# Recurrence decay, direction totals and attention output bank of a two-block AdaLN / attention / MoE kernel

## The chip, the cores and the metric

The kernel runs on one NeuronCore of a Trainium2 chip. The metric is the device time of one execution in microseconds (us). Five engines run their own instruction streams and meet through semaphores: TensorE (PE in the views; PEld is its weight load), VectorE (DVE), ScalarE (ACT), GpSimd (POOL) and SyncE (SP), which here issues all DMAs. SBUF is the working memory, PSUM holds TensorE's results in 8 banks of 512 float32 columns per partition.

## The reference

Shapes: x and f are 4 samples x 256 tokens x 256 channels, float32. Two blocks, each with a bidirectional recurrence (WKV) in front:

```
ek, ekv   = exp(min(f, 30)), exp(min(f, 30)) * f
forward   : a_t = a_{t-1} * decay + ekv_t        b_t = b_{t-1} * decay + ek_t
backward  : the same from the last token to the first
euk       = exp(min(u + f, 30))
num, den  = nf + nb - ekv + euk * f ,  df + db - ek + euk
hidden    = sigmoid(x) * num / max(den, 1e-8) * (0.8 + 0.2 * tf)
decay     = exp(-exp(w)) * (0.5 + 0.5 * tf)      tf = sigmoid(sum(cond)), one per sample

x = x + attention(hidden with w1, u1)            # 16 heads of 16, softmax over 256 keys, output projection
x = x + ffn(hidden with w2, u2)                  # 64 experts of 64, top 6 in 4 of 8 groups, plus a shared expert; relu squared
```

The second block's recurrence takes its gate from the x that attention has updated, but its num and den depend on f alone. So both num/den pairs of a sample can be computed together.

## The kernel before

Channels lie on partitions (two chunks of 128), tokens along the free axis. The kernel has two parts.

**Attention part, up to about 200 us.** It goes through the 4 samples, with the recurrences worked two samples ahead. For sample b:

- `clips(b)` (L710, VectorE) writes the clipped inputs, `exponentials(b)` (L496, ScalarE) turns them into ek, the two euk and exp(-x), and a logarithm.
- `products(b)` (L397, GpSimd) makes ekv, and the correction terms euk - ek and (euk - ek) * f for both blocks: five instructions of 128x512.
- `scans(b, back, first, last)` (L740, VectorE) runs the recurrences, one instruction of 128x256 each at L756: forward and backward, ek and ekv, two blocks, two chunks, 16 per sample, 64 in all. One input is ek or ekv in SBUF, the other the decay, a single column broadcast along the tokens. The decay, 4 columns for each of 4 samples, lies in PSUM bank 5 (L94), written by four instructions at the start.
- `sums` (L410, GpSimd) adds the correction terms to the forward results; for sample 0 VectorE does it in `first_sums`. `totals` (L424, GpSimd) adds forward and backward results to num and den of both blocks, four 128x512 additions per sample; for sample 0 VectorE does it in `first_totals`. `clamp_den` (L768, VectorE) applies the 1e-8.
- The quotient goes over logarithms: `log_den` (ScalarE), `add_logs1` (L437, GpSimd), `reciprocal1` (ScalarE), `hidden1` (L785, VectorE), then the projections on TensorE.
- q and k are each split in two roundings, stored to DRAM and loaded back in a stacked layout (SP's queue), which the scores need. `maximum` (L816, VectorE) takes the row maxima of `scores`; `shifted_scores` gives the scores again, transposed and shifted; `probabilities` (L533, ScalarE) exponentiates them; `values` (L1178, TensorE) multiplies four heads at a time with v into PSUM bank 4, and `evacuate_o` (L541, ScalarE) copies that to SBUF (L546). Bank 4 is the only one, so `values` waits each time for the copy before.

The order on each engine is written out by hand: VectorE's at L977 to L1059, GpSimd's at L450 to L470, ScalarE's at L611 to L668, TensorE's at L1288 to L1332. The second block's gate, router and gate weights of sample b - 1 are woven in between.

**Feed-forward part, from about 198 us.** 34 tiles of 128 expert channels go over two halves of the tokens, 68 units. TensorE's 12 matmuls of 128x512 per unit pace it; GpSimd squares (L475), VectorE gates, rounds and splits (L975, L1068, L1073). It starts when the last `values` is done.

Of the kernel before, what the change touches and what calls it, by code (L numbers as in the profile page):

```python
# [17 lines left out]
P = 128  # L18
B, S, C = 4, 256, 256
TOK = B * S  # L20
KC = C // P
# [35 lines left out]
def bass_adaln_attn_ffn(nc, xT, fT, cond, vecs, w_in, w_out, gate_w, bv, gate_bias, tiles, out):  # L57
# [5 lines left out]
    with ExitStack() as ctx:  # L63
# [27 lines left out]
        cfac = sb("cfac", [P, B])  # L91
        dexp = sb("dexp", [P, 2 * KC])
        dbase = sb("dbase", [P, 2 * KC])
        decay = ps[:, 5, 0:2 * KC * B].rearrange("p (n b) -> p n b", b=B)  # L94

        clip = sb("clip", [P, 4, KC, S])
        gkv = clip[:, 0:2]
# [112 lines left out]
        def bank_t(n):  # L210
            return ps[:, 2 + n % 2, :].rearrange("p (t q) -> p t q", t=QT)

        def bank_o():
            return ps[:, 4, 0:S]


        jobs = [("q", 0), ("k", 0), ("v", 0)]
# [169 lines left out]
        @block.gpsimd  # L387
        def _(pool):
            g = nc.gpsimd

            g.memset(ident[:], 0.0).then_inc(pool_const, 1)
            pool.wait_ge(pool_const, 1)
            g.affine_select(out=ident[:], in_=ident[:], compare_op=ALU.not_equal, fill=1.0, base=0,
                            pattern=[[-1, P]], channel_multiplier=1).then_inc(ident_ready, 1)
            g.memset(unity[:], 1.0).then_inc(unity_ready, 1)

            def products(b):  # L397
                f = f_sb[:, :, tok(b)]
                pool.wait_ge(ld_f[b], 16)
                pool.wait_ge(ex_ready, 4 * b + 3)  # L400
                if b > 0:
                    pool.wait_ge(bwd_ready, 8 * b)
                g.tensor_tensor(ekv[:], ex[:, 0], f, ALU.mult).then_inc(pool_pre, 1)
                for n in range(2):
                    g.tensor_tensor(gk[:, n], gk[:, n], ex[:, 0], ALU.subtract).then_inc(pool_pre, 1)
                for n in range(2):
                    pool.wait_ge(pool_pre, 5 * b + 2 + n)
                    g.tensor_tensor(gkv[:, n], gk[:, n], f, ALU.mult).then_inc(pool_pre, 1)

            def sums(b, first, last):  # L410

                for i in range(first, last):
                    n = i % 2
                    if i < 2:
                        pool.wait_ge(pool_pre, 5 * b + 2 + n)
                        pool.wait_ge(fwd_ready, 8 * b + 2 * n + 2)
                        row, term = 2 + n, gk
                    else:
                        pool.wait_ge(pool_pre, 5 * b + 4 + n)
                        pool.wait_ge(fwd_ready, 8 * b + 4 + 2 * n + 2)  # L420
                        row, term = n, gkv
                    g.tensor_tensor(scan[:, row], scan[:, row], term[:, n], ALU.add).then_inc(esum_ready, 1)

            def totals(b, which):  # L424

                if which == 1:
                    pool.wait_ge(hid1_ready, b)
                    if b > 2:
                        pool.wait_ge(hid2_ready, b - 2)
                dst = ((num1[:], num2[:, b % 3]), (den1[:], den2[:, b % 3]))[which]  # L430
                for n in range(2):
                    pool.wait_ge(esum_ready, 4 * b + 2 * (1 - which) + n + 1)
                    pool.wait_ge(bwd_ready, 8 * b + 4 * (1 - which) + 2 * n + 2)
                    row = 2 * which + n
                    g.tensor_tensor(dst[n], scan[:, row], scan[:, 4 + row], ALU.add).then_inc(numden_ready, 1)

            def add_logs1(b):  # L437
                pool.wait_ge(ln1_ready, 2 * (b + 1))
                g.tensor_tensor(den1[:], den1[:], ex[:, 3], ALU.add).then_inc(lnsum1_ready, 1)

            def add_logs2(b):
                pool.wait_ge(lne2_ready, 2 * (b + 1))
                g.tensor_tensor(den2[:, b % 3], den2[:, b % 3], ex2[:], ALU.add).then_inc(lnsum2_ready, 1)

            def split_hidden(b):
                pool.wait_ge(hid_hi_ready, b + 1)
                g.tensor_tensor(hid_lo[:, :, tok(b)], hid2[:], hid_hi[:, :, tok(b)].bitcast(F32),
                                ALU.subtract).then_inc(hid_lo_ready, 1)

            products(0)  # L450
            products(1)
            sums(1, 0, 4)
            totals(1, 1)
            totals(1, 0)
            add_logs1(1)
            for b in range(B):
                if b + 2 < B:
                    products(b + 2)
                    sums(b + 2, 0, 2)
                if b > 0:  # L460
                    add_logs2(b - 1)
                if b + 2 < B:
                    sums(b + 2, 2, 4)
                if b + 2 < B:
                    totals(b + 2, 1)
                if b > 0:
                    split_hidden(b - 1)
                if b + 2 < B:
                    totals(b + 2, 0)
                    add_logs1(b + 2)  # L470

            def square(n, k):

                pool.wait_ge(relu_ready, n + 1)
                g.tensor_tensor(sq[:, k], relu[:, k], relu[:, k], ALU.mult).then_inc(sq_ready, 1)  # L475

            square(0, 0)
            square(1, 1)
            with pool.Fori(1, NT) as i:
                for k in range(2):  # L480
                    pool.wait_ge(act_ready, 2 * i + k - 1)
                    square(2 * i + k, k)

        @block.scalar
        def _(sc):
# [55 lines left out]
            def evacuate_o(b, grp):  # L541
                sc.wait_ge(pv_ready, 4 * b + grp + 1)
                if b > 0:
                    n = job_no[("ot", b - 1, 1)]
                    sc.wait_ge(misc_full[n % 2], n // 2 + 1)
                a.activation(o_raw[:, grp], bank_o(), ACT.Copy).then_inc(o_raw_ready, 1)  # L546

            def evacuate_o_ch(b):
                job_wait(sc, ("oc", b))
# [150 lines left out]
        def _(dve):  # L700
# [55 lines left out]
                    v.tensor_tensor_scan(dst, decay[:, n * KC + c, b:b + 1].broadcast_to([P, S]), src, 0.0,  # L756
                                         ALU.mult, ALU.add).then_inc((fwd_ready, bwd_ready)[back], 1)

            def first_totals(which):

                dst = ((num1[:], num2[:, 0]), (den1[:], den2[:, 0]))[which]
                for n in range(2):
                    dve.wait_ge(esum_ready, 2 * (1 - which) + n + 1)
                    dve.wait_ge(bwd_ready, 4 * (1 - which) + 2 * n + 2)
                    row = 2 * which + n
                    TT(dst[n], scan[:, row], scan[:, 4 + row], ALU.add).then_inc(numden_ready, 1)

            def clamp_den(b):  # L768

                for n, dst in enumerate((den1[:], den2[:, b % 3])):  # L770
                    dve.wait_ge(numden_ready, 4 * b + 1 + n)
                    v.tensor_scalar(dst, dst, 1e-8, None, ALU.max).then_inc(den_ready, 1)

            def first_sums(which):
                for n in range(2):
# [28 lines left out]
            def add_v_bias(b):  # L804
                job = ("v", b)
                job_wait(dve, job)
                for t in range(QT):
                    if b > 1 and t == 0:
                        dve.wait_ge(pv_ready, 4 * (b - 1))
                    src = job_bank(job)[:, t * C:(t + 1) * C].rearrange("p (h d) -> p h d", d=HD)  # L810
                    TT(v_aug[:, b % 2, t, :, 0:HD], src, bvb[:].rearrange("p (h d) -> p h d", d=HD),
                       ALU.add).then_inc(v_ready, 1)
                dve.wait_ge(v_ready, QT * (b + 1))
                dve.sem_inc(job_free(job), 1)
# [163 lines left out]
            scans(0, 1, 0, 4)  # L978
            scans(0, 0, 4, 8)
            first_sums(1)  # L980
            first_totals(1)
            clamp_den(0)
            scans(0, 1, 4, 8)
            first_sums(0)
            first_totals(0)
            first_logs()
            hidden1(0)
            clips(1)
# [4 lines left out]
            split_qk(0, 1)  # L993
            scans(1, 1, 4, 8)
            add_v_bias(0)
            clips(2)
            clamp_den(1)
            route_last = iter(())
            for b in range(B):
                nxt, nxt2 = b + 1 < B, b + 2 < B  # L1000
# [51 lines left out]
                    hidden2(b - 1)  # L1052
                if nxt2:
                    scans(b + 2, 1, 6, 8)
                if b + 3 < B:
                    clips(b + 3)
                if nxt2:
                    clamp_den(b + 2)
                route_last = router(b - 1) if b > 0 else iter(())  # L1059

            def gated(n, k, s, turns):
# [68 lines left out]
        def _(pe):  # L1130
# [46 lines left out]

            def values(b, grp):  # L1178

                if 4 * b + grp > 0:  # L1180
                    pe.wait_ge(o_raw_ready, 4 * b + grp)
                pe.wait_ge(v_ready, QT * (b + 1))
                pe.wait_ge(prob_ready, H * b + 4 * grp + 4)
                for kt in range(QT):
                    for j in range(4):
                        h = 4 * grp + j
                        last = mm(bank_o()[32 * j:32 * j + 32, :], v_aug[:, b % 2, kt, h, :],  # L1187
                                  prob[:, (H * b + h) % PRING, kt, :], start=(kt == 0), stop=(kt == QT - 1))
                last.then_inc(pv_ready, 1)

# [225 lines left out]
```

## Time and profile before

| | before |
|---|---|
| median of 3 runs | 408.75 us (408.5 to 410.7) |
| profiled execution | 408.75 us |
| its span in the trace | 406.9 us |
| TensorE matmul busy | 317.8 us (78%) |
| VectorE busy | 319.8 us (79%) |
| ScalarE busy | 201.4 us (49%) |
| GpSimd busy | 142.0 us (35%) |

Times in the views are us from the start of the span. A row of a timeline joins neighbouring instructions of one line; its second column is the stretch that they cover, and the bracket at its end is the engine's idle time before it and what ended it. The difference of 1.85 us between the profiled execution's own time and its span lies around the span.

### The profile page before, as it was taken

The numbers are of one execution on the slowest core, as the hardware profiler recorded it, in microseconds if no ns is written. First come the engines' busy times: TensorE is split into PE (matmuls) and PEld (weight loads), VectorE is DVE, ScalarE is ACT, GpSimd is POOL, SyncE is SP. The second block draws the span as 40 slices with busy tenths as digits, with TensorE's granted clock in tenths as the row PEclk, the third lists the DMA queues.
The fourth block names the chain that finished last, engine by engine and source line by source line (L and its number), as shares of the span: only waits on it lengthen the run. The fifth ranks groups of instructions, "written<-read, shape, count | busy, mean of one in ns | idle before, by whom it ended". The sixth has DMA issues, their size and how long they took to land.

```text
span 406.9 us, 6015 instructions
## 1 busy us (share of the span) xinstructions
PE 317.8 (78%) x1552; PEld 245.4 (60%) x1552; DVE 319.8 (79%) x613; ACT 201.4 (49%) x373; POOL 142.0 (35%) x128
## 2 busy tenths in 40 slices
PE   0043388378946897877897897999999999999994
PEld 0032266165735575555575675888888888888882
DVE  6989888857888476786467997888888988888883
ACT  4131216172634255466465554666666666666651
POOL 1519683662073002002223333343344343344331
PEclk9999559658965897796899999999999999999999
DMA  5965907801660077200443555466556555666641
GB/s 173 165 169 153 156 2 187 126 2 54 150 112 2 27 167 121 93 19 10 131 155 111 157 166 190 141 197 191 187 188 192 182 196 192 184 191 192 189 145 52
DMA packets 33055, 55.09 MB, mean 135 GB/s; under 512 B 5207, under 2 KB 13831, under 8 KB 32011
## 3 DMA queue, kind: packets, MB, share of 16 engines
q1 hardware_dynamic: 33034, 54.85, 50.6%
q8 instruction: 9, 0.15, 0.2%
q14 instruction: 12, 0.09, 0.1%
HBM read 47.55 MB, written 5.52 MB: 130 GB/s over the span
## 4 chain that ended last, share of the span: by engine, by line
PE 54%; DVE 26%; issue 6%; ACT 5%; DMA 5%; POOL 2%; SPq 1%; DVEq 0%; ACTq 0%; POOLq 0%
DVE scan L756 7%; PE ps L1272 6%; PE ps L1274 6%; PE ps L1283 6%; PE ps L1273 6%; PE ps L1285 6%; PE ps L1284 6%; PE ps L1187 4%; DVE mx L822 4%; PE ps L1155 3%; PE ps L1144 3%; DMA k_st<-qk_split 3%; DVE q_st L975 2%; DVE scan L1068 2%; PE ps L1174 2%
## 5 line engine op out<-in xcount | busy, mean ns | idle before, releaser
L475 POOL TENSOR_TENSOR scan<-scan 128x512 f32<-128x512 f32 x68 | 73.3, 1078 | 137.5 <-ACT scan L602 135.7
L1073 DVE TENSOR_TENSOR qk_lo<-scan,qk_hi 128x512 fp32r<-128x512 f32 x68 | 69.3, 1019 | 30.6 <-ACT qk_hi L609 30.6
L602 ACT ACTIVATE scan<-ps 128x512 f32<-128x512 f32 x68 | 40.7, 599 | 49.1 <-PE ps L1274 48.9
L1283 PE MATMUL ps<-qk_hi,k_st 128*128 128x512 f32 x136 | 54.4, 400 | 4.5 <-DVE qk_lo L1073 4.3
L822 DVE TENSOR_REDUCE mx<-ps 128x2 f32<-128x512 f32 x64 | 42.3, 682 | 17.1 <-PE ps L1155 15.8
L1272 PE MATMUL ps<-hid_hi,k_st 128*128 128x512 f32 x136 | 54.1, 398 | 2.0 <-DVE q_st L975 2.0
L595 ACT ACTIVATE k_st<-clip 128x512 fp32r<-128x512 f32 x68 | 42.8, 631 | 24.4 <-PE ps L1285 24.4
L1274 PE MATMUL ps<-hid_hi,q_st 128*128 128x512 f32 x136 | 53.8, 395 | 0.0
L1273 PE MATMUL ps<-hid_lo,k_st 128*128 128x512 f32 x136 | 53.4, 393 | 0.0
L1285 PE MATMUL ps<-qk_hi,q_st 128*128 128x512 f32 x136 | 53.3, 392 | 0.0
L1284 PE MATMUL ps<-qk_lo,k_st 128*128 128x512 f32 x136 | 53.3, 392 | 0.0
L1155 PE MATMUL ps<-k_st,q_st 96*128 96x256 f32 x128 | 34.9, 396 | 22.9 <-DMA k_st<-qk_split 21.2
L975 DVE TENSOR_TENSOR q_st<-clip,k_st 128x512 fp32r<-128x512 f32 x68 | 48.6, 716 | 1.7 <-ACT k_st L595 1.7
L539 ACT ACTIVATE prob<-ps 128x512 f32<-128x512 f32 x64 | 36.6, 593 | 23.2 <-PE ps L1174 22.7
L1068 DVE TENSOR_TENSOR scan<-scan,ex 128x512 f32<-128x512 f32 x68 | 46.1, 679 | 0.2 <-DVE o_tok L842 0.2
L1155 PEld LDWEIGHTS ps<-k_st,q_st 96*128 96x128 f32 x128 | 26.9, 274 | 30.1 <-issue 13.7
L609 ACT ACTIVATE qk_hi<-scan 128x512 fp32r<-128x512 f32 x68 | 42.5, 624 | 2.8 <-DVE scan L1068 2.6
L1174 PE MATMUL ps<-q_st,k_st 98*128 98x256 f32 x128 | 34.6, 366 | 10.3 <-ACT prob L539 9.9
L1144 PE MATMUL ps<-hid,wi 128*128 128x256 f32 x64 | 19.2, 457 | 25.9 <-DVE hid L790 25.9
L1174 PEld LDWEIGHTS ps<-q_st,k_st 98*128 98x128 f32 x128 | 25.3, 241 | 16.4 <-ACT prob L539 12.0
L1283 PEld LDWEIGHTS ps<-qk_hi,k_st 128*128 128x128 f32 x136 | 25.5, 188 | 14.5 <-DVE qk_lo L1073 8.2
L1144 PEld LDWEIGHTS ps<-hid,wi 128*128 128x128 f32 x64 | 14.3, 233 | 29.0 <-issue 26.7
(120 smaller groups left out, 473.7 us busy)
## 6 DMA issues: line engine op xcount, KB each, us to landing
clip<-in_tiles SPq DMA_DIRECT2D x68, 256.0 KB, 3.0
ex<-gates SPq DMA_DIRECT2D x136, 128.0 KB, 2.9
q_st<-qk_split SPq DMA_DIRECT2D x16, 256.0 KB, 4.8
k_st<-qk_split SPq DMA_DIRECT2D x32, 128.0 KB, 5.6
qk_split<-qk_hi SPq DMA_DIRECT2D x8, 256.0 KB, 2.2
qk_split<-qk_lo SPq DMA_DIRECT2D x8, 256.0 KB, 2.2
f_sb<-in_fT SPq DMA_DIRECT2D x4, 256.0 KB, 11.0
x_sb<-in_xT SPq DMA_DIRECT2D x4, 256.0 KB, 9.9
```

What stands on the lines that cost most here:

```text
L475: g.tensor_tensor(sq[:, k], relu[:, k], relu[:, k], ALU.mult).then_inc(sq_ready, 1)
L822: v.tensor_reduce(mx[:, b % 2, h], bank_s(n), AX_X, ALU.max).then_inc(max_ready, 1)
L975: TT(t_lo[:, k], raw[:, k], t_hi[:, k].bitcast(F32), ALU.subtract).then_inc(t_lo_ready, 1)
L1073: TT(act_lo[:, k], act[:, k], act_hi[:, k].bitcast(F32), ALU.subtract).then_inc(act_lo_ready, 1)
L1155: last = mm(bank_s(n)[:, qt], q_st[0:MAXROW, slot(b, h // HB), h % HB, qt * P:(qt + 1) * P], k_st[0:MAXROW, slot(b, h // HB), h % HB, :], ...
L1174: last = mm(bank_t(n)[:, kt], k_st[0:MAXROW + 2, slot(b, h // HB), h % HB, kt * P:(kt + 1) * P], q_st[0:MAXROW + 2, slot(b, h // HB), h % ...
L1272: mm(bank_h(k), w_hi, x_hi, start=(c == 0), stop=False)
L1273: mm(bank_h(k), w_hi, x_lo, start=False, stop=False)
L1274: last = mm(bank_h(k), w_lo, x_hi, start=False, stop=(c == KC - 1))
L1283: mm(acc, w_hi, act_hi[:, k], start=first, stop=False, skip_group_check=True)
L1284: mm(acc, w_hi, act_lo[:, k], start=False, stop=False, skip_group_check=True)
L1285: last = mm(acc, w_lo, act_hi[:, k], start=False, stop=final, skip_group_check=True)
```

## The change

1. `decay` becomes an SBUF tensor. Bank 5 comes free.
2. The output bank alternates between 4 and 5 by group. `values` of group n waits for the copy of group n - 2.
3. `totals` on GpSimd goes, and so do `first_totals` and `clamp_den` on VectorE. One function `num_den(b, which)` on VectorE does the additions of all four samples; with `which` = 1 (the denominators) it also clamps, at once. It is called for sample 1 before and after `clips(2)`, and for samples 2 and 3 between the last recurrences and the next clips.

```
-        decay = ps[:, 5, 0:2 * KC * B].rearrange("p (n b) -> p n b", b=B)
+        decay = sb("decay", [P, 2 * KC, B])
...
-        def bank_o():
-            return ps[:, 4, 0:S]
+        def bank_o(n):
+            return ps[:, 4 + n % 2, 0:S]
...
-            def totals(b, which):
-
-                if which == 1:
-                    pool.wait_ge(hid1_ready, b)
-                    if b > 2:
-                        pool.wait_ge(hid2_ready, b - 2)
-                dst = ((num1[:], num2[:, b % 3]), (den1[:], den2[:, b % 3]))[which]
-                for n in range(2):
-                    pool.wait_ge(esum_ready, 4 * b + 2 * (1 - which) + n + 1)
-                    pool.wait_ge(bwd_ready, 8 * b + 4 * (1 - which) + 2 * n + 2)
-                    row = 2 * which + n
-                    g.tensor_tensor(dst[n], scan[:, row], scan[:, 4 + row], ALU.add).then_inc(numden_ready, 1)
...
-            totals(1, 1)
-            totals(1, 0)
             add_logs1(1)
...
-                if b + 2 < B:
-                    totals(b + 2, 1)
                 if b > 0:
                     split_hidden(b - 1)
                 if b + 2 < B:
-                    totals(b + 2, 0)
                     add_logs1(b + 2)
...
+            def num_den(b, which):
+
+                if b > 0:
+                    dve.wait_ge(hid1_ready, b)
+                if b > 2:
+                    dve.wait_ge(hid2_ready, b - 2)
+                dst = ((num1[:], num2[:, b % 3]), (den1[:], den2[:, b % 3]))
                 for n in range(2):
...
+                    dve.wait_ge(esum_ready, 4 * b + 2 * (1 - which) + n + 1)
+                    dve.wait_ge(bwd_ready, 8 * b + 4 * (1 - which) + 2 * n + 2)
                     row = 2 * which + n
...
+                    TT(dst[which][n], scan[:, row], scan[:, 4 + row], ALU.add).then_inc(numden_ready, 1)
+                if which == 1:
+                    for n in range(2):
+                        dve.wait_ge(numden_ready, 4 * b + 1 + n)
+                        v.tensor_scalar(dst[1][n], dst[1][n], 1e-8, None, ALU.max).then_inc(den_ready, 1)
...
             add_v_bias(0)
+            num_den(1, 1)
             clips(2)
-            clamp_den(1)
+            num_den(1, 0)
...
                     scans(b + 2, 1, 6, 8)
+                    num_den(b + 2, 1)
+                    num_den(b + 2, 0)
                 if b + 3 < B:
                     clips(b + 3)
-                if nxt2:
-                    clamp_den(b + 2)
...
-                if 4 * b + grp > 0:
-                    pe.wait_ge(o_raw_ready, 4 * b + grp)
+                if 4 * b + grp > 1:
+                    pe.wait_ge(o_raw_ready, 4 * b + grp - 1)
```

## Rows read from the trace of the kernel before

**Rows 1.** The page's chain that ended last, its shares by line.
```profile
DVE scan L756 7%; PE ps L1272 6%; PE ps L1274 6%; PE ps L1283 6%; PE ps L1273 6%; PE ps L1285 6%; PE ps L1284 6%; PE ps L1187 4%; DVE mx L822 4%; PE ps L1155 3%; PE ps L1144 3%; DMA k_st<-qk_split 3%; DVE q_st L975 2%; DVE scan L1068 2%; PE ps L1174 2%
```

**Rows 2.** That chain in order of time, 25 to 60 us: start, length, what.
```profile
28.28 2.88 DVE scan L756 x5
...
36.40 0.78 DVE qk_lo L798 x2
...
40.67 6.05 DMA k_st<-qk_split
...
46.85 0.78 PE ps L1155 x2
```

**Rows 3.** Timeline of GpSimd, 0 to 200 us.
```profile
9.81 1.26 POOL L403 TENSOR_TENSOR ekv<-ex,f_sb 128x512 f32<-128x512 f32 x1 [7.43 <-ACT ex L503]
...
13.47 2.49 POOL L408 TENSOR_TENSOR clip<-ex,f_sb 128x512 f32<-128x512 f32 x2
29.32 1.27 POOL L403 TENSOR_TENSOR ekv<-ex,f_sb 128x512 f32<-128x512 f32 x1 [13.36 <-ACT ex L503]
...
37.88 2.50 POOL L422 TENSOR_TENSOR scan<-scan,clip 128x512 f32<-128x512 f32 x2
...
87.23 2.97 POOL L408 TENSOR_TENSOR clip<-ex,f_sb 128x512 f32<-128x512 f32 x2
97.40 2.49 POOL L422 TENSOR_TENSOR scan<-scan,ex 128x512 f32<-128x512 f32 x2 [7.20 <-DVE scan L756]
...
113.13 2.50 POOL L422 TENSOR_TENSOR scan<-scan,clip 128x512 f32<-128x512 f32 x2
...
121.84 2.50 POOL L435 TENSOR_TENSOR num<-scan 128x512 f32<-128x512 f32 x2
124.30 1.26 POOL L439 TENSOR_TENSOR den<-den,ex 128x512 f32<-128x512 f32 x1
```

**Rows 4.** Timeline of VectorE, 8 to 130 us.
```profile
8.72 4.75 DVE L756 TENSOR_TENSOR_SCAN scan<-ps,ex 128x256 f32<-128x256 f32 x8 [0.77 <-ACT ex L503]
...
26.02 1.13 DVE L719 TENSOR_SCALAR clip<-f_sb,vec 128x256 f32<-128x256 f32 x4
...
72.68 2.40 DVE L756 TENSOR_TENSOR_SCAN scan<-ps,ekv 128x256 f32<-128x256 f32 x4
...
99.14 0.88 DVE L798 SCALAR_TENSOR_TENSOR qk_lo<-ps,vec,qk_hi 128x256 fp32r<-128x256 f32 x2 [0.73 <-ACT qk_hi L523]
```

**Rows 5.** Instructions of one line: ns min/median/max (L756, L822).
```profile
L756 DVE TENSOR_TENSOR_SCAN scan<-ps,ex x32: 660/664/691, 8.7 to 113.2; 128x256 f32<-128x256 f32 x32
L756 DVE TENSOR_TENSOR_SCAN scan<-ps,ekv x32: 655/662/691, 13.4 to 116.7; 128x256 f32<-128x256 f32 x32
...
L822 DVE TENSOR_REDUCE mx<-ps x64: 621/682/693, 47.7 to 177.2; 128x2 f32<-128x512 f32 x64
```

**Rows 6.** Lines L790, L772, L766; then timelines of VectorE and GpSimd at 254.
```profile
L790 DVE SCALAR_TENSOR_TENSOR hid<-num,cfac,den x4: 743/762/1217, 25.0 to 129.9; 128x512 f32<-128x512 f32 x4
...
L772 DVE TENSOR_SCALAR den<-den x8: 411/414/1467, 18.2 to 119.0; 128x512 f32<-128x512 f32 x8
...
L766 DVE TENSOR_TENSOR num<-scan x2: 676/676/677, 22.4 to 23.0; 128x512 f32<-128x512 f32 x2
...
254.05 1.11 DVE L1073 TENSOR_TENSOR qk_lo<-scan,qk_hi 128x512 fp32r<-128x512 f32 x1 [1.12 <-ACT qk_hi L609]
...
253.58 1.04 POOL L475 TENSOR_TENSOR scan<-scan 128x512 f32<-128x512 f32 x1 [4.22 <-ACT scan L602]
```

**Rows 7.** Timeline of ScalarE, 24 to 205 us.
```profile
81.77 2.17 ACT L503 ACTIVATE ex<-clip 128x512 f32<-128x512 f32 x4
...
125.59 0.63 ACT L513 ACTIVATE den<-den 128x512 f32<-128x512 f32 x1 [4.89 <-POOL den L439]
```

**Rows 8.** Timeline of TensorE, 24 to 205 us.
```profile
79.48 1.94 PE L1187 MATMUL ps<-prob,v_aug 128*32 128x256 f32 x16 [3.36 <-ACT o_raw L546]
...
195.67 1.93 PE L1187 MATMUL ps<-prob,v_aug 128*32 128x256 f32 x16 [0.48 <-ACT o_raw L546]
```

More of the change, by code:

```diff
@@ L545, in evacuate_o @@
                     sc.wait_ge(misc_full[n % 2], n // 2 + 1)
-                a.activation(o_raw[:, grp], bank_o(), ACT.Copy).then_inc(o_raw_ready, 1)
+                a.activation(o_raw[:, grp], bank_o(4 * b + grp), ACT.Copy).then_inc(o_raw_ready, 1)
             def evacuate_o_ch(b):
@@ L757, in scans @@
                                          ALU.mult, ALU.add).then_inc((fwd_ready, bwd_ready)[back], 1)
-            def first_totals(which):
-                dst = ((num1[:], num2[:, 0]), (den1[:], den2[:, 0]))[which]
+            def num_den(b, which):
[4 more added lines that the diff above has]
+                dst = ((num1[:], num2[:, b % 3]), (den1[:], den2[:, b % 3]))
                 for n in range(2):
-                    dve.wait_ge(esum_ready, 2 * (1 - which) + n + 1)
-                    dve.wait_ge(bwd_ready, 4 * (1 - which) + 2 * n + 2)
+                    dve.wait_ge(esum_ready, 4 * b + 2 * (1 - which) + n + 1)
+                    dve.wait_ge(bwd_ready, 8 * b + 4 * (1 - which) + 2 * n + 2)
                     row = 2 * which + n
[L766 to L772, printed above, removed]
+                    TT(dst[which][n], scan[:, row], scan[:, 4 + row], ALU.add).then_inc(numden_ready, 1)
[3 more added lines that the diff above has]
+                        v.tensor_scalar(dst[1][n], dst[1][n], 1e-8, None, ALU.max).then_inc(den_ready, 1)
             def first_sums(which):
@@ L980, in _ @@
             first_sums(1)
-            first_totals(1)
-            clamp_den(0)
+            num_den(0, 1)
             scans(0, 1, 4, 8)
             first_sums(0)
-            first_totals(0)
+            num_den(0, 0)
             first_logs()
@@ L1186, in values @@
                         h = 4 * grp + j
-                        last = mm(bank_o()[32 * j:32 * j + 32, :], v_aug[:, b % 2, kt, h, :],
+                        last = mm(bank_o(4 * b + grp)[32 * j:32 * j + 32, :], v_aug[:, b % 2, kt, h, :],
                                   prob[:, (H * b + h) % PRING, kt, :], start=(kt == 0), stop=(kt == QT - 1))
```

## The prediction

> **What bounds the kernel now.** I read the page's chain first, by line [rows 1]. Its largest single entry is a VectorE line, the recurrences of L756; the feed-forward loop behind 200 us is TensorE-bound and no edit touches it. So the question is the stretch up to 200 us. The chain in order of time shows how that stretch is paced at its start: twelve recurrences, sums and a hidden state; twelve recurrences again, the split of k, then a store and a load of k [rows 2], and only then the first score. Until 47 us VectorE alone sets the time. The reader is to see, next, what GpSimd does beside it: its timeline [rows 3] has five products from 9.81 to 15.96, and nine products and sums from 29.32 to 40.38, all on top of VectorE's recurrences [rows 4]. Yet none of the 64 recurrences is slow: 655 to 691 ns, whether GpSimd is busy or not [rows 5]. Other VectorE instructions are not so safe, and that decides the case.
>
> **What GpSimd does to VectorE.** In the loop, an addition whose two inputs lie in SBUF starts at 254.05 while a GpSimd product runs from 253.58 for 1.04. It takes 1.11 instead of its usual 0.67: it ends 0.54 after the product does, as if it had only then begun [rows 6]. The hidden state of L790, also with two SBUF tensors, takes 1217 ns at worst against a median of 762; the clamp of L772 1467 against 414 [rows 6]. It works the other way too: two GpSimd products that take 2.49 alone (at 13.47) took 2.97 at 87.23, where that hidden state came between them [rows 3]. The recurrences differ from all these in one point: their decay comes from PSUM, so each has one SBUF input [rows 5]. The change gives them a second one.
> [...]
>
> **The price of one meeting.** GpSimd starts a product every 1.22 (2.49 for two overlapping by a little). One VectorE instruction of 0.6 to 0.7 between two of them costs GpSimd 2.97 - 2.49 = 0.48. If the two engines take turns, one GpSimd operation and one recurrence make a pair of 1.22 + 0.48 = 1.70. A recurrence alone takes 4.75/8 = 0.59 [rows 4]. So each GpSimd operation beside recurrences costs VectorE 1.70 - 0.59 = 1.1. Ends: 0, if a broadcast decay doesn't count as an input; 1.27, GpSimd's whole operation, if nothing overlaps. I take 1.1, since rows 6 show a complete wait, not a share.
>
> **Edit 1, decay moved from PSUM to SBUF.**
> - Sample 0: twelve recurrences and five GpSimd operations, which the later recurrences and sums need anyway. 5 x 1.1 = +5.5. All of it is on the path: nothing else runs at that time.
> - Sample 1: of the first twelve recurrences ten meet the nine operations from 29.32; only the first split of q (0.8 like the second in rows 2, and one of its inputs in PSUM, so it doesn't wait) hides most of one of them. 9 x 1.1 - 0.9 = +9.0. The store of qk_lo and the k load of 6.05 [rows 2] follow at once, so they shift whole. Most of what VectorE owes afterwards runs under those two transfers.
> - Samples 2 and 3 have fewer meetings. The two sums at 97.40 hit one recurrence (+1.2), of which 0.73 is idle time before 99.14 [rows 3, 4]: +0.5. Three operations up to 115.63, the log sum and the two sums at 113.13, hit the backward recurrences: about 3 x 1.1, less the 0.45 that the hidden state there no longer pays, some +2.9, which meets edit 2 below. Sample 2's few meetings stand in slack: about 0 to +0.8, taken at 0 together with edit 2's gain there.
> The recurrence itself: a VectorE instruction of 512 columns takes 682 ns from PSUM (L822) and 676 from SBUF (L766) [rows 5, 6], the latter with both inputs in SBUF; so I take no change of length; ends -5 and +5 ns each, x64 = 0.3 either way.
> The Trainium skill ("VectorE: DVE Perf Modes", the errata section) gives a fixed 120 cycles for a PSUM source and 58 for an SBUF one at 0.96 GHz. By it, as an estimate, each recurrence would be 65 ns shorter and all 64 together 4.1 us; rows 5 and 6 don't show such a step.
>
> **Edit 2, twelve additions (totals) of samples 1 to 3 moved from GpSimd to VectorE.** GpSimd drops 12 x 1.25, VectorE gains 12 x 0.676 at least. Ordering and queues: `num_den` waits on VectorE for GpSimd's sums; behind it stand the clips and then the next sample's maxima, for which TensorE waits.
> - Sample 1: the additions (four x 0.65) run at about 51 to 56 shifted time, where VectorE waited for the k load. Clips were slowed before by the totals on GpSimd and no longer are. Cost 0; if the load ended earlier, up to 2.6.
> - Sample 2: clips(3) come after four additions now. ScalarE's exponentials of sample 3, at 81.77 before [rows 7], need the clips. Recurrences end at 75.08; + 4 additions 2.6, two clamps 0.8, clips 1.9 (the four halves 1.13 and two of about 0.4) [rows 4, 6], and 0.5 for one meeting with GpSimd = 80.9, a gain of 0.9, which the late recurrences of edit 1 take back. Net 0.
> - Sample 3: before, ScalarE waited until 125.59 [rows 7] for GpSimd's log sum at 124.30, which stood behind two totals of 2.50 at 121.84 [rows 3]. Without them -2.4. But the recurrences end 2.9 later. Net +0.5.
> So samples 2 and 3 cost +0.5 +0.5 = +1.0 with both edits.
>
> **Edit 3, two banks for the attention output.** TensorE no longer waits for the copy of L546 before the next `values`. Such waits stand at the first two sample boundaries (3.36 at 79.48 is the longer) and before the last group (0.48 at 195.67) [rows 8]. At the first two TensorE is next late for ScalarE's probabilities behind the exponentials or the log chain, so they are worth nothing by themselves (if that cover went, up to 1.9 each, the length of `values` in rows 8). The last one is worth 0.48: the feed-forward waits behind it. Take -0.45.
>
> **Sum.** +5.5 + 9.0 + 1.0 - 0.45 = +15.0. The profiled execution took 408.75 us (span 406.9, 1.85 around it), the same as the median of three. 408.75 + 15.0 = 423.8.
>
> **Rivals.**
> - A, no meeting: a decay broadcast from one column doesn't count as a second tensor. Then sample 0 and 1 cost 0, and edit 2 and 3 give what is above without the losses: -0.9 -2.4 -0.45 = -3.7, 405.0. For it: no row shows this form. Against: every other two-input form in rows 6 waits. It decides on one thing, the length of a recurrence beside GpSimd: under 0.7 it is A, over 1.2 the forecast. This is the rival on the other side. Chance 0.12.
> - B, VectorE keeps the port through a run of recurrences and GpSimd waits. Sample 0 pays just as much, because the sums need the products: up to 5 x 1.25 = 6.3. In sample 1 the split comes after only one forced product (about +1.5 there), but seven more stand before the clips and maxima, +4 past the k load. 6.3 + 1.5 + 4 + 1.0 - 0.45 = +12.4, 421.2. For it: back-to-back VectorE issue leaves little gap. Against: in rows 6 whoever comes second gets its turn after one instruction. Chance 0.17.
> - C, the recurrences meet GpSimd but each is shorter from SBUF. For that the step would have to be far more than the 5 ns between L822 and L766; at 25 to 30 ns for some 45 of them on the path it is -1.2 or so on the forecast, 422.6. The skill's figure above belongs to it, and by it the sum would be about 420 as an estimate. Chance 0.04.
> - D, the price is right but most of it is absorbed: the k load of sample 1 turns out to be paced by something else, and gains at the later boundaries cover the rest; within 0.5% of before. Against: the chain holds no slack between 28 and 47 us. Chance 0.05.
>
> **How the numbers follow.** Forecast 0.62, A 0.12, B 0.17, C 0.04, D 0.05. The forecast's own range is 417 (pair of 1.55) to 430 (1.27 per operation, and +4 at the later boundaries). The range for 8 in 10 reaches below to 412, past B and C, and leaves A out: 412 to 430. Half a per cent, some 2 us, is about what a measurement here can tell from none: faster 0.12, same 0.05, slower 0.83.
>
> **What would show it.** Right: L756 rows with a mean well over 0.67, some at 1.3 to 1.8, all beside GpSimd; GpSimd's L403 to L422 at 1.7 in places; first score at about 61 us instead of 46.85; the loop unchanged. Edit 2 right: twelve VectorE additions, GpSimd's log sum of sample 3 directly behind the hidden split. Edit 3 right: no wait of `values` for ScalarE. Wrong: recurrences at 0.66 throughout, or a first score before 52 us.

## The result: slower, 420.5 us against 408.6

The changed kernel takes 420.51 us, the median of four runs (419.2 to 427.56), against 408.62 for the kernel before. The ratio is 1.0281, with a 95% interval of 1.021 to 1.0353. Medians and ranges in this document are of all executions of a kernel, of which some fell in a slower state of the chip (here the one of 427.56); the ratios compare the fast ones alone. The difference is +11.9 us by the medians. The execution whose trace follows took 422.82 us (span 421.0), so it is 2.3 above the median, and the traced difference is 422.82 - 408.75 = 14.1 us.

| | before | after |
|---|---|---|
| median | 408.6 us | 420.5 us |
| profiled execution | 408.75 us | 422.82 us |
| span | 406.9 us | 421.0 us |
| VectorE busy | 319.8 us | 340.1 us |
| GpSimd busy | 142.0 us | 133.1 us |
| hidden state of sample 0 | 25.01 us | 30.08 us |
| first score | 46.85 us | 60.16 us |
| ScalarE's exponentials of sample 3 | 81.77 us | 95.49 us |
| first feed-forward matmul | 197.53 us | 211.29 us |

The last four rows say where the time went: 5.1 us in sample 0, another 8.2 until the first score, 0.4 between the first score and the exponentials of sample 3, nothing to speak of from there to the feed-forward part, whose length differs by the last 0.3.

The recurrences of the changed kernel (one line's instructions, ns min/median/max) answer rows 5:

```profile
L738 DVE TENSOR_TENSOR_SCAN scan<-decay,ex x32: 658/697/1710, 8.8 to 129.0; 128x256 f32<-128x256 f32 x32
L738 DVE TENSOR_TENSOR_SCAN scan<-decay,ekv x32: 658/666/1682, 18.6 to 133.0; 128x256 f32<-128x256 f32 x32
```

The shortest are as short as before, and the longest 1.0 us longer. So the operand's place doesn't make an instruction slow; something does that only at times. VectorE's timeline of the changed kernel, for rows 4, shows when:

```profile
8.76 9.89 DVE L738 TENSOR_TENSOR_SCAN scan<-decay,ex 128x256 f32<-128x256 f32 x8 [0.77 <-ACT ex L485]
18.58 2.40 DVE L738 TENSOR_TENSOR_SCAN scan<-decay,ekv 128x256 f32<-128x256 f32 x4
...
37.76 6.49 DVE L738 TENSOR_TENSOR_SCAN scan<-decay,ekv 128x256 f32<-128x256 f32 x4
```

And GpSimd's timeline of the same kernel, for rows 3:

```profile
9.85 1.27 POOL L403 TENSOR_TENSOR ekv<-ex,f_sb 128x512 f32<-128x512 f32 x1 [7.48 <-ACT ex L485]
11.07 3.25 POOL L405 TENSOR_TENSOR ex<-ex 128x512 f32<-128x512 f32 x2
14.29 3.24 POOL L408 TENSOR_TENSOR clip<-ex,f_sb 128x512 f32<-128x512 f32 x2
```

The reader is to see two things. While GpSimd works (9.85 to 17.53) eight recurrences take 9.89 instead of 4.75; once it stops, four take 2.40, as ever. And GpSimd's pairs take 3.25 instead of 2.49: both engines are slower by what the other does. The four recurrences at 37.76 stand beside GpSimd all the way: 6.49 / 4 = 1.62 us each, and two GpSimd products take 3.25, also 1.62 each. One of each in turn, 1.62 a pair: the engines alternate. Their starts show it too: recurrences at 37.76, 39.37 and 42.57, GpSimd's operations at 38.86, 40.46 and 42.06. A recurrence alone is 0.59, so a meeting costs VectorE 1.03 us. 5 x 1.03 = 5.1 in sample 0; nine operations less what the split of q hides, 9 x 1.03 - 0.9 = 8.4, in sample 1, where 8.2 were measured.

TensorE's timeline of the changed kernel has the second bank at work, for rows 8:

```profile
90.52 1.94 PE L1171 MATMUL ps<-prob,v_aug 128*32 128x256 f32 x16
...
207.72 3.64 PE L1171 MATMUL ps<-prob,v_aug 128*32 128x256 f32 x32
```

No bracket with a wait for ScalarE's copy stands behind either any more, and the last two groups run as one. What that is worth in time is another question, taken up below.

### The profile page after: what moved, and what is told of

It is laid out like the page before. It is cut to its first block, busy times and chain, and to the rows that moved or that the text cites. A ratio compares the mean times of both kernels' runs of the same rounds, so it can differ in the third digit from the quotient of the medians.

```text
span 421.0 us, 6016 instructions
## 1 busy us (share of the span) xinstructions
PE 320.3 (76%) x1552; PEld 246.8 (59%) x1552; DVE 340.1 (81%) x625; ACT 201.3 (48%) x373; POOL 133.1 (32%) x116
## 4 chain that ended last, share of the span: by engine, by line
PE 46%; DVE 12%; issue 3%; ACT 3%; DMA 2%; POOL 1%; DVEq 0%; SPq 0%; ACTq 0%
PE ps L1256 6%; PE ps L1258 6%; PE ps L1267 6%; PE ps L1257 6%; PE ps L1268 6%; PE ps L1269 6%; PE ps L1171 3%; DVE q_st L959 2%; DVE scan L1052 2%; DVE mx L806 2%; PE ps L1139 1%; DMA k_st<-qk_split 1%; PE ps L1158 1%; DVE qk_lo L1057 1%; PE ps L1128 1%
## 5 line engine op out<-in xcount | busy, mean ns | idle before, releaser
L1139 PEld LDWEIGHTS ps<-k_st,q_st 96*128 96x128 f32 x128 | 26.0, 264 | 35.4 <-issue 12.7
L738 DVE TENSOR_TENSOR_SCAN scan<-decay,ex 128x256 f32<-128x256 f32 x32 | 33.8, 1118 | 2.0 <-ACT ex L485 1.6
```

Source lines behind the costliest of these rows:

```text
L1139: last = mm(bank_s(n)[:, qt], q_st[0:MAXROW, slot(b, h // HB), h % HB, qt * P:(qt + 1) * P], k_st[0:MAXROW, slot(b, h // HB), h % HB, :], ...
```

## The experiments

The theory is the one above: a recurrence with two SBUF inputs takes turns with GpSimd. The rivals: the additions moved to VectorE cost the time; the SBUF operand is slow by itself; the second bank does more than its last wait. Each kernel was timed in turns with the kernel before on one chip, but in two series on two chips: edits 1 alone, 2 alone, 1 and 2, and the mixed decay in the first (the kernel before at 408.67), the others in the second (407.95). The changed kernel itself was in neither. So where kernels of different series are compared, a few us can be the series; edit 2 alone, which was in both, shows how much.

**Edit 1 alone.** Only the decay's place is changed.

```
-        decay = ps[:, 5, 0:2 * KC * B].rearrange("p (n b) -> p n b", b=B)
+        decay = sb("decay", [P, 2 * KC, B])
```

> The kernel before with edit 1 alone: the decay in SBUF, totals still on GpSimd, one output bank. Theory (two-input recurrences take turns with GpSimd, 1.62 us a pair as in the trace after, so 1.03 us lost per GpSimd operation): the first score at about 60 us as in the kernel after (+13.3), and more behind it than there, because the totals of samples 2 and 3 now meet backward recurrences too, 2 to 3 operations each: +2.5 and +2.5. About 427 us, 424 to 430. Rival (the additions moved to VectorE are what costs): at most 2 us over the kernel before, with recurrences at 0.66. A rival within the theory (totals on GpSimd wait for the recurrences anyway, so no more meetings): 422 to 423.

Measured: 431.74 us (429.53 to 432.65), ratio 1.0566 (1.0534 to 1.0598). One line alone costs 23 us, twice what all three edits cost together. The additions are not what costs. The number is 4.7 over the forecast and above its range. VectorE's and GpSimd's timelines of this kernel show more meetings than I had counted for sample 2:

```profile
85.60 3.51 DVE L756 TENSOR_TENSOR_SCAN scan<-decay,ex 128x256 f32<-128x256 f32 x4
89.03 4.46 DVE L756 TENSOR_TENSOR_SCAN scan<-decay,ekv 128x256 f32<-128x256 f32 x4
...
87.09 1.47 POOL L435 TENSOR_TENSOR den<-scan 128x512 f32<-128x512 f32 x1 [1.30 <-DVE scan L756]
89.25 1.50 POOL L435 TENSOR_TENSOR den<-scan 128x512 f32<-128x512 f32 x1 [0.69 <-DVE scan L756]
```

Eight backward recurrences take 3.51 + 4.46, some 7.9, where rows 4 have 2.40 for four. GpSimd can add a total only once two recurrences are done, and then meets the next. The exponentials of sample 3 come at 99.80, +18.0, where the first score is at 60.86, +14.0: so 4.0 were lost between the two, not 2.5, and another 3 us follow up to the first feed-forward matmul (218.53, +21.0). The other 2 us of the 23 lie in the feed-forward part, where the granted clock was 0.92 and 0.91 in two stretches (below).

**Edit 2 alone.** The totals on VectorE, decay in PSUM and one output bank as before: the kernel before with the change's `num_den` and without `totals`, `first_totals` and `clamp_den`.

```
+            num_den(1, 1)
             clips(2)
-            clamp_den(1)
+            num_den(1, 0)
...
-            totals(1, 1)
-            totals(1, 0)
             add_logs1(1)
```

> Edit 2 alone: the totals of samples 1 to 3 on VectorE, decay in PSUM, one output bank. Theory: recurrences at 0.66 us throughout, first score at 46.9; the wait for GpSimd's log sum at the second boundary goes (-2.4), ScalarE's exponentials of sample 3 start 0.9 earlier (-0.9 at most, less what values then waits for the copy). 405 to 406.5 us. Rival (the additions cost): 410 to 420.

Measured: 406.39 us (403.86 to 407.61), ratio 0.9945 (0.9921 to 0.9969): a gain of 2.3. The recurrences are at 655 to 691 ns. This part of the change is a good one. In its trace the first feed-forward matmul starts at 193.08, 4.45 us earlier than before, yet the span is only 1.1 shorter. The windows of the two kernels say why; columns are PE, PEld, DVE, ACT and POOL busy, the granted clock, DMA. First the ten us from the first feed-forward matmul on, before:

```profile
197.53:207.53 10.00, 9.20 (x50) 7.38 (x47) 5.75 (x12) 4.94 (x9) 3.67 (x3) 0.99 0.44 145
```

The same ten us, and twenty us from 50 behind it on, with edit 2 alone:

```profile
193.08:203.08 10.00, 9.21 (x42) 7.37 (x39) 4.63 (x9) 4.86 (x9) 3.11 (x3) 0.81 0.30 96
243.08:263.08 20.00, 17.74 (x72) 14.01 (x71) 14.36 (x22) 9.96 (x18) 5.93 (x6) 0.91 0.50 148
```

42 matmuls instead of 50 in the first ten us, with the same busy time, at a granted clock of 0.81: part of the stretch ran at the lower of the two levels. In the second stretch the clock is 0.91 and 72 matmuls are done, where the kernel before, at 1.00, has 79. Together some 3 us of the 4.45 go back this way.

**Edit 2 alone, a second time,** in the other series, beside the kernel with the late second bank at the end of this section.

> Edit 2 alone once more, on the same chip as the kernel with the late second bank, to compare the two. 406.4 us as the first time, 405 to 407; the granted clock of the feed-forward part below 1.00 in one or two stretches of ten to twenty us, as in its first trace.

Measured: 403.55 us (401.74 to 408.05), ratio 0.9866 (0.9835 to 0.9898). That is below the expected 405 to 407, a miss. Same program, and a gain of 4.4 instead of 2.3; the two intervals of the ratio don't touch. Its traced execution has the clock at 1.00 in the first ten us and again 0.91 in the later stretch. So the gain is real in both series and its size isn't fixed to better than 2 to 3 us (2.2 and 5.5 by the two ratios).

**Edits 1 and 2, without edit 3.** The changed kernel with one output bank.

```
-        def bank_o(n):
-            return ps[:, 4 + n % 2, 0:S]
+        def bank_o():
+            return ps[:, 4, 0:S]
...
+                if 4 * b + grp > 0:
+                    pe.wait_ge(o_raw_ready, 4 * b + grp)
```

> Edits 1 and 2, without edit 3: the kernel after with a single output bank. Theory: the second bank is worth its last wait, 0.48 us, and nothing at the boundaries, so 0.4 to 0.6 over the kernel after: about 421 us. Rival (the second bank also carries the sample boundaries): 1.5 to 4 over it, 422 to 424.5.

Measured: 421.7 us (420.75 to 423.69), ratio 1.0341 (1.0313 to 1.0368), 1.2 over the changed kernel's median where 0.4 to 0.6 were expected. But the two are from different series, and the interval overlaps the changed kernel's own (1.021 to 1.0353): no difference is shown. The wait for the copy before the last group is back at 0.50. At the first boundary the bank gives nothing here: from the start of the log to the start of the exponentials it is 4.27 with one bank (89.71 to 93.98) and with two (91.22 to 95.49), since both wait for the clips behind the four additions. Nor do the traces show the bank's worth. This one, with one bank, reaches the first feed-forward matmul at 207.96, 3.3 us before the changed kernel's 211.29: 1.4 of that is gained between the first score (60.06) and the exponentials (93.98), 2.0 behind sample 3's reciprocal (138.00), where the granted clock was 0.85 against 0.78. In its feed-forward part 1.2 us of it go back. So two traces differ by several times the 0.5 us in question.

**Edits 1 and 3, without edit 2.** Edit 1 alone, and the two banks.

> Edits 1 and 3, without edit 2: decay in SBUF, two output banks, totals still on GpSimd. Theory: in the trace of edit 1 alone values waits 6.19, 2.45 and 0.50 us for a copy; the first two stand before ScalarE's exponentials or the log sum, which the bank doesn't touch, so only 0.5 goes: about 431 us, 430 to 432. Rival (the second bank pays at the boundaries): 427 to 429.

Measured: 427.26 us (425.88 to 428.23), ratio 1.0466 (1.0437 to 1.0496), 4.4 below edit 1 alone by the medians. A miss: the rival's number. The two kernels are from different series, though, and edit 2 alone gained 2 to 3 us more in this series than in the other, so the size of the 4.4 is not sure. The traces bear out only a part of it. Where the bank acts at the first boundary is seen in ScalarE's timeline. With edit 1 alone:

```profile
98.57 0.63 ACT L513 ACTIVATE den<-den 128x512 f32<-128x512 f32 x1 [1.10 <-POOL den L439]
99.52 0.38 ACT L546 ACTIVATE o_raw<-ps 128x256 f32<-128x256 f32 x1 [0.32 <-PE ps L1187]
99.80 1.66 ACT L503 ACTIVATE ex<-clip 128x512 f32<-128x512 f32 x3
```

With edits 1 and 3:

```profile
98.04 0.63 ACT L513 ACTIVATE den<-den 128x512 f32<-128x512 f32 x1 [1.11 <-POOL den L439]
98.58 0.36 ACT L546 ACTIVATE o_raw<-ps 128x256 f32<-128x256 f32 x1
98.84 1.66 ACT L503 ACTIVATE ex<-clip 128x512 f32<-128x512 f32 x3
```

The exponentials stand behind ScalarE's copy of the second group. With one bank that copy comes 0.95 after the reciprocal has started, because the group itself had waited for the first copy; with two it comes 0.54 after it. So the bank gives 0.4 us here (the other 0.5 of the 0.96 were there before the reciprocal) and 0.5 at the last group, 0.9 in all. The first feed-forward matmul is at 216.02 against 218.53, -2.5, and behind it the granted clock is 1.00 in both stretches, against 0.92 and 0.91 with edit 1 alone. So of the 4.4 the traces give 0.9 to waits for the bank; the rest goes with differences of the clock and of the series, and whether the second bank has a part in the clock's is not settled. The 0.91 in the later stretch is there in the four traces of one-bank kernels of this study and in none of the two-bank ones, but the kernel before has one bank and 1.00.

**The change without the losses of the first two samples.** The kernel after, with the decay of samples 0 and 1 in bank 5 and that of samples 2 and 3 in SBUF.

```
+        decay_ps = ps[:, 5, 0:2 * KC * B].rearrange("p (n b) -> p n b", b=B)
+        decay_sb = sb("decay", [P, 2 * KC, B])
...
+                    decay = decay_ps if b < 2 else decay_sb
                     v.tensor_tensor_scan(dst, decay[:, n * KC + c, b:b + 1].broadcast_to([P, S]), src, 0.0,
```

> The kernel after, but samples 0 and 1 take their decay from PSUM bank 5, samples 2 and 3 from a copy in SBUF; bank 5 serves the output from sample 0's second group on, after those recurrences. Theory: the two losses at the start (5.1 in sample 0, 8.2 in sample 1 up to the k load) go in full, and the later meetings stay: 420.5 - 13.3 + 0.3 for four more small instructions = 407.5 us, 406 to 409. Rival (the loss is of all recurrences alike, not only beside GpSimd at the start): at least 413.

Measured: 407.21 us (405.08 to 412.01), ratio 0.9964 (0.9941 to 0.9988), 13.3 below the changed kernel by the medians (13.0 by the ratios, the two being from different series), within the expected 406 to 409. Its first score is at 46.53, 13.6 earlier than the changed kernel's. Its trace holds both forms side by side (one line's instructions):

```profile
L740 DVE TENSOR_TENSOR_SCAN scan<-ps,ex x16: 662/664/690, 8.7 to 35.8; 128x256 f32<-128x256 f32 x16
...
L740 DVE TENSOR_TENSOR_SCAN scan<-decay,ex x16: 657/682/1696, 58.0 to 112.9; 128x256 f32<-128x256 f32 x16
```

The same instruction in the same program, with PSUM decay never over 690 ns although fourteen GpSimd operations run beside it, with SBUF decay up to 1696. Almost the whole cost of the SBUF decay, as it stands in the change, lies in samples 0 and 1.

**GpSimd taken away instead of the operand.** The kernel after, with the five products of sample 0 on VectorE.

```
-            products(0)
             products(1)
...
             scans(0, 1, 0, 4)
+            dve.wait_ge(ex_ready, 3)
+            TT(ekv[:], ex[:, 0], f_sb[:, :, tok(0)], ALU.mult).then_inc(pool_pre, 1)
+            for n in range(2):
+                TT(gk[:, n], gk[:, n], ex[:, 0], ALU.subtract).then_inc(pool_pre, 1)
+            for n in range(2):
+                dve.wait_ge(pool_pre, 2 + n)
+                TT(gkv[:, n], gk[:, n], f_sb[:, :, tok(0)], ALU.mult).then_inc(pool_pre, 1)
             scans(0, 0, 4, 8)
```

> The kernel after, with the five products of sample 0 on VectorE instead of GpSimd. Theory (an SBUF decay costs a recurrence nothing by itself, only beside GpSimd): sample 0's twelve recurrences run at 0.59 each again, so 5.1 us go and five instructions of 0.6 come: hidden state of sample 0 at about 28.0 us instead of 30.08, total 418.5 us, 417.5 to 419.5. Rival (the SBUF operand itself is slow): recurrences stay above 1 us in sample 0, and the total rises to 423 or more.

VectorE's timeline of this kernel:

```profile
8.76 4.77 DVE L737 TENSOR_TENSOR_SCAN scan<-decay,ex 128x256 f32<-128x256 f32 x8 [0.77 <-ACT ex L484]
...
27.96 0.75 DVE L773 SCALAR_TENSOR_TENSOR hid<-num,cfac,den 128x512 f32<-128x512 f32 x1 [0.70 <-ACT den L494]
```

Eight recurrences with SBUF decay in 4.77 instead of 9.89, the hidden state at 27.96 where 28.0 was expected. The operand costs nothing by itself: that rival falls. But the total, 420.32 us (418.97 to 422.59), ratio 1.0296 (1.0262 to 1.0331), is not below the changed kernel's, and lies outside the expected 417.5 to 419.5: a miss. Of the 2.1 us gained, 1.4 are left at the first score (58.75) and 0.6 at the first feed-forward matmul (210.69). One place where it went is seen in windows of 14 us that start equally far (2.5 us) behind the exponentials of sample 3. The kernel after:

```profile
98.00:112.00 14.00, 10.34 (x73) 8.13 (x73) 11.07 (x17) 6.77 (x14) 7.94 (x7) 0.83 0.02 6
```

With the products on VectorE:

```profile
96.30:110.30 14.00, 12.02 (x68) 8.84 (x69) 9.24 (x15) 5.97 (x12) 6.79 (x6) 0.57 0.01 3
```

The granted clock was 0.57 against 0.83, 68 matmuls were done instead of 73, and two groups of `values` start 3.02 apart (104.17, 107.19) instead of 1.81 (105.15, 106.96). Why the clock was lower there is not shown.

**A version that keeps PSUM decay and still has two banks.** Edit 2 alone, and bank 5 as second output bank from sample 2's second group on, when the last recurrence has read its decay.

```
+        def bank_o(n):
+            return ps[:, 5 if n > 8 and n % 2 else 4, 0:S]
...
+                n = 4 * b + grp
+                if n > 0:
+                    pe.wait_ge(o_raw_ready, n - 1 if n > 8 else n)
+                if n == 9:
+                    pe.wait_ge(bwd_ready, 8 * B)
```

> Decay in PSUM bank 5 for all samples, totals on VectorE, and bank 5 taken as a second output bank from sample 2's second group on, when the last recurrence is done. Theory: what edit 2 alone gives, and the last wait of values (0.50) less: first feed-forward matmul at 192.6 us against 193.1 with edit 2 alone and 197.5 before. If TensorE's granted clock falls as before in the feed-forward part, 403.5 us; if it dips there as with edit 2 alone (0.81 and 0.91 in two stretches), 406. Rival (a tail of VectorE work sets the end of the attention part, so the bank gives nothing): like edit 2 alone, within 0.2.

Measured: 404.54 us (400.69 to 410.92), ratio 0.9884 (0.9842 to 0.9925). It beats the kernel before by 3.4 us, but not edit 2 alone in the same series (403.55). In its trace, of an execution of 407.89 us, the last two groups of `values` run as one (192.81), yet the first feed-forward matmul comes at 196.38, not at the expected 192.6. With 0.5 us at stake and a spread of several us, whether the late bank gives anything stays open.

## Why the prediction was right, and where it was off

The forecast was 423.8 us, slower with a chance of 0.83, range 412 to 430; measured were 420.5.

- **What bounds the kernel.** Right: the start is VectorE's up to the split of k, the store and load of k follow at once, and what VectorE lost came through whole. The 13.3 us lost at the first score are 13.8 at the first feed-forward matmul.
- **Two SBUF inputs meet GpSimd.** Right, and shown from both sides: putting the decay back to PSUM for two samples takes 13.3 us away, and taking GpSimd away in sample 0 makes the SBUF recurrences fast again. The Trainium skill ("SBUF — State Buffer", section "Who interferes with whom") states just this for two-input instructions; these runs show it for a recurrence whose second input is one broadcast column.
- **The one point in which the recurrences differ.** This reading was wrong. The prediction names the clamp of L772 among the instructions that wait and says that the recurrences differ from all of them by having one SBUF input. But the clamp reads one SBUF tensor too, and so does the first instruction of the clips, which waited as well. In the kernel before, beside GpSimd's totals, it is

```profile
40.65 1.23 DVE L716 TENSOR_SCALAR clip<-f_sb 128x512 f32<-128x512 f32 x1 [0.26 <-DVE v_aug L811]
```

where the same instruction takes 0.42 at 25.68, while GpSimd is idle. So two SBUF inputs are enough to make a recurrence wait, but one input does not make every VectorE instruction safe. What sets clamp and clip apart from the recurrences with PSUM decay no run here shows. The forecast did not hang on it, since the change gives the recurrences two.

- **Price of a meeting.** The term was mis-sized: 1.1 us by a pair of 1.70, measured 1.03 by a pair of 1.62. The 0.48 that one hidden state of 0.6 to 0.7 costs GpSimd [rows 3] stood for what a recurrence costs it, measured 0.38 (3.25/2 against 2.49/2). Over fourteen meetings that is 1 us: +5.5 and +9.0 forecast, +5.1 and +8.2 measured, 1.2 less.
- **Length of a recurrence from SBUF.** No change was taken from the nearest rows; the shortest are 658 ns, against 655 and 660 before. The Trainium skill's fixed cycles for PSUM and SBUF sources ("VectorE: DVE Perf Modes", errata section) would have made each 65 ns shorter by an estimate; the trace differs, and the measurement decides.
- **Samples 2 and 3, with edits 2 and 3: +1.0 and -0.45.** Sum +0.55, measured +0.45, but that agreement is luck. By places the forecast was +0.5 up to the exponentials of sample 3, +0.5 from there to its reciprocal and -0.45 behind it; the traces have +0.41, -0.03 and +0.07. And the trace with edits 1 and 2 alone, which lacks the bank, has -2.8 in place of the +0.45. These small terms are neither confirmed nor refuted; what is seen is that `values` waits for no copy any more and that GpSimd's log sum of sample 3 (137.98) follows its hidden split (136.76) directly. That edit 3 gives nothing at the first boundary is right for the full change, where the exponentials wait for the clips. It isn't right in general: without edit 2 the bank gives 0.4 there, because ScalarE's copy of the second group stands ahead of the exponentials. That was to be read in rows 7 and 8: exponentials at 81.77, directly behind a `values` that ended at 81.42 after a wait of 3.36.
- **Edit 2 by itself.** Rival A's sum had -0.9 and -2.4 for it, -3.3. Measured were -2.3 and -4.4 in two series. From the first score to the exponentials of sample 3 its two traces gain 0.97 and 0.08, from there to the reciprocal of sample 3 4.6 and 2.2, against 34.92 and 43.82 before. The two places are the forecast ones. The sizes scatter, the larger gain going with a granted clock of 0.80 in the second stretch against 0.75 (0.73 before). With edit 1 in place it is worth ten (431.7 to 421.7), since GpSimd's totals then hit recurrences. The prediction's sum for all three edits didn't need that interaction; the expectation for edit 1 alone counted two to three such meetings in each of samples 2 and 3, and was 4.7 too low.
- **Rivals.** A fell: some recurrences take 1.7. B, VectorE keeping its place through a run, fell as well, although its 421.2 is nearest to the median: the timelines show strict turns, 1.62 and 1.62, and up to the k load sample 1 lost 8.2, where B has 1.5. C fell because the recurrences got no shorter (658 ns at least), D because the whole 13.3 reached the feed-forward part.
- **The last step.** The sum was made from one execution of the kernel before, and its +15.0 answers to the traced pair's +14.1, while the medians differ by 11.9. Of the 3.3 us between forecast and result, 2.3 are what the traced execution lies above the median (422.8 against 420.5); the other 1.0 is the price of a meeting, 1.2 too much, less small differences elsewhere.

## What to carry to other kernels

Before an operand is moved from PSUM to SBUF, look at what GpSimd does during the instructions that read it: a recurrence with two SBUF tensors takes turns with GpSimd's operations, and both slow down. Instructions with one SBUF tensor have to be looked up too, as the clips here waited and the recurrences did not. A small operand held in PSUM can be what keeps a long run of VectorE instructions clear of GpSimd. A sum that comes out right does not show its terms: here the large ones were confirmed at their places in the trace, the small ones were not. And an edit should be tried alone: here the one that freed a bank cost 23 us, the one that moved work onto the busier engine gained 2 to 4 by the medians, and the sum hid both.

## What the runs showed of the hardware

- Recurrences with both inputs in SBUF and GpSimd's 128x512 operations alternate, one instruction each, as long as both have work: 1.62 us for a recurrence of 0.59 and an operation of 1.22, some 0.19 less than their sum. With the decay in PSUM the same recurrences took at most 691 ns beside the same operations.
- TensorE's granted clock differs between executions of one program at the same place: 0.81 and 1.00 in the first ten us of the feed-forward part, in two traces of edit 2 alone. Two kernels that differ by a shift of 1.7 us ahead of a stretch of 14 us had 0.83 and 0.57 there; that the shift is the cause is not shown. From the first feed-forward matmul to the end of the span it is 209.4 to 209.7 us in the traces with 0.97 to 1.00 in the first ten us and 1.00 later, and 210.9 to 212.7 in those with 0.91 in the later stretch: 1.2 to 3.4 us, as much as the smaller edits are worth.
